# A DLRM tower: two more one-hot tables, fewer gathers and direct products, host-laid weights

### What does this kernel compute?

```python
e = jnp.stack([tbl_0[ids[:, 0]], ..., tbl_25[ids[:, 25]]], axis=1)
combined = jnp.concatenate([dense_features[:, None, :], e], axis=1)      # 512 x 27 x 128
interactions = jnp.einsum('bnd,bmd->bnm', combined, combined)
interactions_flat = interactions[:, _TRIU_I, _TRIU_J]                    # 351 pairs
z = jnp.concatenate([dense_features, interactions_flat], axis=1)
h = jnp.concatenate([z, r_dense_features], axis=1)                       # 607 columns
h = jnp.maximum(h @ W_top1 + b_top1, 0.0)                                # 512
h = jnp.maximum(h @ W_top2 + b_top2, 0.0)                                # 256
y = h @ W_top3
```

### What does the change do?

Features 22 and 25 become one-hot tables as well: nine tables in five phases of 1, 2, 2, 2 and 2, and 17 gathers a tile. Features are renumbered so that groups are contiguous in `feat_T`. The Gram has 24 slots (48 columns a matmul, six chunks of `pairs`), and three products a tile are left to VectorE. numpy now repeats the ids over 128 partitions (int16), pads the one-hot tables to eight rows a partition, lays `W_top1` as it stands in SBUF, and gives dense^T and the biases transposed. All loads but the gathers stay on SyncE's queue, in a new order, with the first table in two parts. Dense^T is both feature 0 and the moving operand of the dense matmuls of layer 1. The memory of `h1_T` and `h2_T` is now that of `stage`.

```diff
-NDIRECT = 7
+NDIRECT = 3
...
-ONEHOT = (9, 10, 14, 16, 17, 18, 20)
-FETCH_RUNS = (((21, 22, 23, 24),), ((19,), (25, 26)), ((8, 11), (12, 13)), ((0, 1, 2, 3),), ((4, 5, 6, 7),),
-              ((15,),))
-GROUPS_AFTER_PHASE = ((0, 1), (2, 3), (4, 5), ())
+ONEHOT_FEATURES = (9, 10, 14, 16, 17, 18, 20, 22, 25)
+FEATURE_AT = (0, 1, 2, 3, 4, 5, 6, 7, 8, 11, 12, 13, 15, 19, 21, 23, *ONEHOT_FEATURES, 24, 26)
+PHASES = ((0,), (1, 2), (3, 4), (5, 6), (7, 8))
+HALF = 2
+FETCH_GROUPS = ((25, 26), (12, 13, 14, 15), (8, 9, 10, 11), (1, 2, 3), (4, 5), (6, 7))
+GROUPS_IN_PHASE = ((), (), (), (), (5,))
+GROUPS_AFTER_PHASE = ((), (0, 1), (2,), (3, 4), ())
...
-N_WARM = 6
+N_WARM = 3
...
+            sp.dma_start(stage[:, 0, 0:HALF * P], tables_onehot[0, :, 0:HALF * P]).then_inc(first_half_in, 16)
+            sp.dma_start(stage[:, 0, HALF * P:], tables_onehot[0, :, HALF * P:]).then_inc(table_in[0], 16)
+            load_ids(1)
+            load_table(1)
+            load_table(2)
+            load_ids(2)
+            sp.dma_start(dense_T[:, :, :], dense_t[:, :, :]).then_inc(dense_t_in, 16)
+            load_table(3)
...
+                for part in (tbl_hi, tbl_lo):
+                    if part is tbl_lo:
+                        for k in GROUPS_IN_PHASE[v]:
+                            transpose_group(0, k)
+                    for c in range(n_oc):
+                        for e in es:
...
-                    nc.tensor.matmul(h1_at(t, m), w1_dense[:, 0, m * P:(m + 1) * P], feat_T[:, t, :, 0],
+                    nc.tensor.matmul(h1_at(t, m), w1_dense[:, 0, m * P:(m + 1) * P], dense_T[:, t, :],
...
-                if v == n_phase - 1:
-                    direct_pairs(0, 0, n_direct // 2)
...
-            direct_pairs(0, n_direct // 2, n_direct)
-            dve.wait_ge(wd_in, 32)
+            direct_pairs(0, 0, n_direct)
+            dve.wait_ge(w1_in, 16 * (N_CHUNK + 2))
+            dve.wait_ge(vec_in, 16)
...
-                    if t + 1 < nt - 1:
-                        e0 = DIRECT_BETWEEN * (u - t * n_gb)
-                        direct_pairs(t + 1, e0, e0 + DIRECT_BETWEEN)
+                if t + 1 < nt:
+                    direct_pairs(t + 1, 0, n_direct)
```

More of the change, by code:

```diff
@@ L29 @@
 I32 = mybir.dt.int32
+I16 = mybir.dt.int16
 ALU = mybir.AluOpType
@@ L55, with pair_row, w1_rows, dlrm_tower @@
 LAST_GROUPS = (4, 5)
-DIRECT_BETWEEN = 6
-VEC_PHASE = 1
-N_WARM = 6
-W1_AHEAD = 6
+N_WARM = 3
 PADS = Q - NF
-FETCH_GROUPS = tuple(tuple(n for run in group for n in run) for group in FETCH_RUNS)
-FETCHED = tuple(n for group in FETCH_GROUPS for n in group if n > 0)
+FETCHED = tuple(n for group in FETCH_GROUPS for n in group)
 DIRECT = (0, *range(NSLOT + 1, NF))
 DIRECT_PAIRS = tuple((i, j) for i in DIRECT for j in DIRECT if i < j)
-def dlrm_tower(nc, dense, ids, ids_onehot, tables, w1, b1, w2, b2, w3, out):
+N_CHUNK = NSLOT // 4
+N_PAIRS = NF * (NF - 1) // 2
+DIRECT_AT = tuple((N_CHUNK - 1 - e // (4 * PADS), Q * (e // PADS % 4) + NF + e % PADS)
+                  for e in range(len(DIRECT_PAIRS)))
+def pair_row(i, j):
+    i, j = sorted((FEATURE_AT[i], FEATURE_AT[j]))
+    return P + i * (2 * NF - 1 - i) // 2 + j - i - 1
+def w1_rows():
+    out = []
+    for i in range(1, NSLOT + 1):
+        c, p0 = (i - 1) // 4, Q * ((i - 1) % 4)
+        out.append((c, p0, pair_row(0, i)))
+        out.extend((c, p0 + j, pair_row(i, j)) for j in range(i + 1, NF))
+    out.extend((c, p, pair_row(i, j)) for (c, p), (i, j) in zip(DIRECT_AT, DIRECT_PAIRS))
+    assert len({row for _, _, row in out}) == len({(c, p) for c, p, _ in out}) == N_PAIRS
+    return out
+def dlrm_tower(nc, dense, dense_t, ids, ids_onehot, tables, tables_onehot, w1, w2, vec, out):
     batch, _ = ids.shape
     nt = batch // P
-    h1n = w1.shape[1]
+    h1n = w1.shape[2]
     h2n = w2.shape[1]
@@ L79, in dlrm_tower @@
     n_direct = len(DIRECT_PAIRS)
[L80 to L89, removed]
+    n_oc = tables_onehot.shape[2] // P
+    nh = len(ONEHOT_AT)
+    n_phase = len(PHASES)
+    n_products = 3
     n_stage, n_hi = 3, 2 * HS
     n_ring = n_oc + 4
[L92 to L117, removed]
+    assert sorted(FEATURE_AT) == list(range(NF)) and NSLOT % 4 == 0
+    assert sorted(ONEHOT_AT + FETCHED) == list(range(1, NF)) and batch == 512
+    assert all(n in FETCH_GROUPS[0] for n in DIRECT[1:])
+    assert n_direct <= 4 * PADS and m2 == 2
     with ExitStack() as ctx:
@@ L139, in dlrm_tower @@
         rows = sb("rows", [P, 2, len(FETCHED), P])
+        dense_T = sb("dense_T", [P, nt, P])
         feat_T = sb("feat_T", [P, nt, P, Q])
@@ L142, in dlrm_tower @@
         direct = sb("direct", [P, 2, P])
-        pairs = sb("pairs", [P, 2, nc_pair, P])
-        w1_pair = sb("w1_pair", [P, nc_pair, h1n])
-        w1_dense = sb("w1_dense", [P, 2, h1n])
+        pairs = sb("pairs", [P, 2, N_CHUNK, P])
+        w1_sb = sb("w1_sb", [P, N_CHUNK + 2, h1n])
+        w1_pair = w1_sb[:, 0:N_CHUNK, :]
+        w1_dense = w1_sb[:, N_CHUNK:, :]
         w2_sb = sb("w2_sb", [P, m1, h2n])
-        vec_rows = sb("vec_rows", [m1 + 2 * m2, P])
         vec_T = sb("vec_T", [P, m1 + 2 * m2])
@@ L151, in dlrm_tower @@
         w3_sb = vec_T[:, m1 + m2:m1 + 2 * m2]
-        h1_T = sb("h1_T", [P, m1, P])
-        h2_T = sb("h2_T", [P, m2, P])
+        h1_T = stage[:, 0, 0:h1n].rearrange("p (m b) -> p m b", m=m1)
+        h2_T = stage[:, 1, 0:h2n].rearrange("p (m b) -> p m b", m=m2)
         y_sb = sb("y_sb", [P, nt])
@@ L203, in dlrm_tower, with buffer_of, table_ready @@
         out_done = sem("out_done")
-        def phase_tables(v):
-            return min(HS, nh - HS * v)
+        def buffer_of(u):
+            return (u + n_phase) % 2
+        def table_ready(h, c):
+            return 1 if h == 0 and c < HALF else h + 2
         def fetched_count(k):
-            return sum(n > 0 for n in FETCH_GROUPS[k])
+            return len(FETCH_GROUPS[k])
         def rows_slot(n):
@@ L225, in copy_group @@
         def copy_group(copy, t, k):
[L227 to L233, removed]
+            group = FETCH_GROUPS[k]
+            return copy(feat_T[:, t, :, group[0]:group[-1] + 1].rearrange("d p n -> d n p"),
+                        ps_feat[:, k % 2, 0:len(group), :])
         def copy_onehot(copy, v, e, t0, t1):
-            return copy(feat_T[:, t0:t1, :, ONEHOT[HS * v + e]],
+            return copy(feat_T[:, t0:t1, :, ONEHOT_AT[PHASES[v][e]]],
                         ps_onehot[:, v % 2, e, t0 * P:t1 * P].rearrange("d (t p) -> d t p", p=P))
@@ L263, in load_ids @@
             def load_ids(v):
[L264 to L274, removed]
+                h0, h1 = batch * PHASES[v][0], batch * (PHASES[v][-1] + 1)
@@ new lines, in load_ids, with load_table, load_w1 @@
+                sp.dma_start(ids_all[:, h0:h1], ids_onehot[:, h0:h1]
+                             ).then_inc(ids_in[v], 16)
+            def load_table(h):
+                if h >= n_stage:
+                    sp.wait_ge(lo_ready, h - n_stage + 1)
+                sp.dma_start(stage[:, h % n_stage, :], tables_onehot[h, :, :]).then_inc(table_in[h], 16)
+            def load_w1(c0, c1):
+                for c in range(c0, c1):
+                    sp.dma_start(w1_sb[:, c, :], w1[:, c, :]).then_inc(w1_in, 16)
@@ L276, in _ @@
             sp.dma_start(idx[:, :], ids.rearrange("(p t) f -> p (t f)", t=nt)).then_inc(idx_in, 16)
             load_ids(0)
[L278 to L299, removed]
@@ new lines, in _ @@
+            load_ids(2)
+            sp.dma_start(dense_T[:, :, :], dense_t[:, :, :]).then_inc(dense_t_in, 16)
+            load_table(3)
+            load_ids(3)
+            sp.dma_start(dense_sb[:, :, :], dense.rearrange("(p t) d -> p t d", t=nt)).then_inc(dense_in, 16)
+            load_table(4)
+            load_w1(0, 1)
+            load_table(5)
+            load_ids(4)
+            load_w1(1, 2)
+            load_table(6)
+            load_w1(2, 4)
+            load_table(7)
+            load_w1(4, 5)
@@ L303, in _ @@
+            load_table(8)
+            load_w1(5, N_CHUNK + 2)
+            sp.dma_start(vec_T[:, :], vec[:, :]).then_inc(vec_in, 16)
             sp.dma_start(w2_sb[:, :, :], w2.rearrange("(m p) n -> p m n", p=P)).then_inc(w2_in, 16)
@@ L327, in _ @@
                     for n in group:
-                        if n == 0:
-                            continue
-                        c = t * NSPARSE + n - 1
+                        f = FEATURE_AT[n] - 1
+                        c = t * NSPARSE + f
                         pool.indirect_dma_start(
-                            rows[:, t % 2, rows_slot(n), :], None, tables[n - 1][:, :],
+                            rows[:, t % 2, rows_slot(n), :], None, tables[f][:, :],
                             bass.IndirectOffsetOnAxis(ap=idx[:, c:c + 1], axis=0),
@@ L341, in lookup_onehot @@
                     pe.wait_ge(onehot_copied, v - 1)
[L342 to L345, removed]
-                                                                   for e in es]
-                else:
```

(114 more changed lines are left out.)

72 lines of the change are left out of this document (24 added, 48 removed).

### Where does the old version spend its time?

How to read it: one execution, slowest core, us unless ns; L and a number is a source line. 1 busy time by engine, 2 the same in 40 slices (tenths; PEclk the granted TensorE clock), 3 DMA queues, 4 the chain that set the end, 5 groups by cost and what they waited for, 6 DMA issues and landing times.

```text
span 181.2 us, 2680 instructions
## 1 busy us (share of the span) xinstructions
PE 116.8 (64%) x997; PEld 97.2 (54%) x997; DVE 76.2 (42%) x297; ACT 65.5 (36%) x133; POOL 77.0 (42%) x85
## 2 busy tenths in 40 slices
PE   6489993993216585322166883212189999989794
PEld 5278872761112363211075772211189999988693
DVE  1599960800002940000069830000099749973802
ACT  7186995424101820000074340000081459143810
POOL 5777777777770047777500057777300000000000
PEclk9969997597555569655557997555556999999999
DMA  5998887482120002122200011221100000000000
GB/s 95 320 331 232 283 253 170 106 240 63 44 58 14 2 14 61 46 58 49 52 2 0 0 32 44 58 56 45 43 5 0 0 4 0 4 0 4 0 4 2
DMA packets 6682, 12.67 MB, mean 70 GB/s; under 512 B 2062, under 2 KB 3310, under 8 KB 6669
## 3 DMA queue, kind: packets, MB, share of 16 engines
q1 hardware_dynamic: 4237, 7.51, 14.4%
q0 software_dynamic: 2432, 4.99, 10.2%
HBM read 12.49 MB, written 0.00 MB: 69 GB/s over the span
## 4 chain that ended last, share of the span: by engine, by line
PE 31%; another core or an unknown queue 29%; DVE 19%; issue 13%; ACT 4%; DMA 3%; SPq 0%; DVEq 0%; ACTq 0%
DVE onehot L511 9%; PE ps_gram L403 8%; PE ps_h L433 8%; PE ps_h L460 5%; DVE tbl_lo L566 3%; PE ps_feat L373 3%; DMA ids_all<-in_ids_onehot 3%; ACT pairs L257 3%; DVE products L527 3%; DVE pairs L257 2%; PE ps_gram L359 2%; PE ps_h L420 2%; PE ps_feat L433 1%; ACT h_T L654 1%
## 5 line engine op out<-in xcount | busy, mean ns | idle before, releaser
L331 POOL DMA_INDIRECT rows<-in_tbl,idx x76 | 76.1, 1001 | 51.1 <-DVE direct L527 27.7
L403 PE MATMUL ps_gram<-feat_T 128*59 128x40 f32 x512 | 26.7, 241 | 36.0 <-issue 35.4
L403 PEld LDWEIGHTS ps_gram<-feat_T 128*59 128x59 f32 x512 | 22.0, 151 | 41.9 <-issue 41.9
L257 DVE COPY pairs<-ps_gram 27x80 f32<-27x80 f32 x64 | 18.8, 294 | 58.1 <-ACT pairs L689 26.8
L257 ACT COPY pairs<-ps_gram 27x80 f32<-27x80 f32 x64 | 19.0, 297 | 27.5 <-remote 24.1
L511 DVE TENSOR_SCALAR onehot<-ids_all,row_of 128x1024 fp32r<-128x1024 int32 (+1 forms) x28 | 17.3, 683 | 27.0 <-remote 22.0
L359 PE MATMUL ps_gram<-onehot,tbl_hi 128*128 128x512 f32 x56 | 20.2, 515 | 5.7 <-ACT tbl_hi L666 3.2
L230 ACT COPY feat_T<-ps_feat 128x128 f32<-128x128 f32 (+2 forms) x20 | 12.3, 690 | 28.3 <-PE ps_feat L373 20.1
L359 PEld LDWEIGHTS ps_gram<-onehot,tbl_hi 128*128 128x128 f32 x56 | 13.9, 254 | 11.5 <-issue 7.4
L433 PE MATMUL ps_h<-pairs,w_pair 128*128 128x128 f32 x140 | 17.8, 276 | 2.7 <-DVE pairs L257 1.5
L359 PE MATMUL ps_gram<-onehot,tbl_lo 128*128 128x512 f32 x56 | 16.1, 431 | 4.4 <-issue 2.4
(11 more groups left out here) (46 smaller groups left out, 87.7 us busy)
## 6 DMA issues: line engine op xcount, KB each, us to landing
stage<-in_tbl SPq DMA_DIRECT2D x7, 448.0 KB
ids_all<-in_ids_onehot SPq DMA_DIRECT2D x3, 512.0 KB, 5.3
rows<-in_tbl,idx POOLq DMA_INDIRECT x76
w_dense<-in_W_top SPq DMA_DIRECT2D x2, 256.0 KB
w_sb<-in_W_top SPq DMA_DIRECT2D x1, 512.0 KB
stage<-in_tbl SPq DMA_DIRECT2D x7, 52.0 KB
dense_sb<-in_r_dense_features SPq DMA_DIRECT2D x1, 256.0 KB
ids_all<-in_ids_onehot SPq DMA_DIRECT2D x1, 256.0 KB
```

The lines of the kernel that those rows point to most:

```text
L257: return copy(pairs[Q * r:Q * r + NF, t % 2, :, p0:p0 + GS * (GB - 1) + 1:GS], src)
L331: pool.indirect_dma_start(rows[:, t % 2, rows_slot(n), :], None, tables[n - 1][:, :], bass.IndirectOffsetOnAxis(ap=idx[:, c:c + 1], axis=0 ...
L403: last = nc.tensor.matmul(ps_gram[out0:out0 + half_rows, u % 2, q, :, 0:NSLOT], feats.rearrange("d g n -> d (g n)")[:, 0:half_rows], feats ...
```

### What were the times without the change?

| what | before |
|---|---|
| time, median of 3 | 186.71 us (185.56 to 187.54) |
| the profiled execution's own time | 183.02 us |
| its span | 181.2 us |
| TensorE matmul busy | 116.8 us (64%), 997 matmuls |
| VectorE, ScalarE busy | 76.2 us, 65.5 us |
| GpSimd busy | 77.0 us (42%), 85 instructions |
| mean granted clock of TensorE | 0.765 of full speed |
| chain that ended last | TensorE 31%, "another core or an unknown queue" 29%, VectorE 19%, "issue" 13% |
| GpSimd waiting for VectorE's direct products | 27.7 us, twice |
| HBM read | 12.49 MB |

### What was expected?

GpSimd's gathers were taken to set the pace: 186.7 - 10 (shorter runs) - 6 (third run sooner) - 2 (start) + 7 (two tables) - 3 (overlap) + 1 (tail) = 174 us, 8 times in 10 between 162 and 186.

### Did it help?

Change in run time: -9.2%.

| what | before | after |
|---|---|---|
| time, median of 10 runs each | 185.76 us (180.58 to 187.62) | 166.03 us (164.15 to 168.58) |
| ratio, with its 95% interval | | 0.908 (0.897 to 0.919) |
| the profiled execution, its span | 183.02 us, 181.2 us | 166.53 us, 164.4 us |
| first gather run | 38 gathers, 2.8 to 54.3 us | 34 gathers, 2.9 to 49.3 us |
| gap to the second run | 11.3 us | 5.3 us |

A ratio with an interval leaves disturbed runs out; one without is that of the medians, which for the change itself is 0.894.

The account below looks back on a forecast made before the run.

Parts of the forecast that it names:

- GpSimd's gather runs set the pace: Whole kernel: time is three gather runs (38, 19 and 19), the gaps between them, and a tail of some 50 us.
- Shorter runs: GpSimd's three gather runs: 8 of 76 gathers fewer, 5 us off the first run, 2.5 us off each other.
- The third run 6 us sooner: Between gather runs: 19 of 22 direct products per tile leave VectorE, so the third run starts about 6 us sooner.
- The first gap, 2 us longer by the sum: Before the second gather run: the sum's terms -2 (start), +7 (two more tables) and -3 (overlap).
- 7 us lost to the two more tables: One-hot phases: 32 more matmuls, about 10 us, partly inside the shorter first run; 5 to 8 us come back.
- 3 us saved by an overlap of the second run with the last phase: Second gather run: it overlaps the last one-hot phase, entered as -3 us in the sum.
- The start, 2 us: Kernel start: the first one-hot phase has one table and small id loads, saving about 2 us.
- The tail, 1 us: Behind the last gathers: wider Gram slots, sixth chunk, longer picks cost about 3 us; unstrided dense^T returns about 2.
- The strongest way to the other side: Last phase's 32 matmuls under the second run take 22 us, not 10; about 193 us. Slower by over 1%: 0.12.

### Why was the prediction right, and where its sum was off?

The forecast was 174 us (162 to 186) and the time is 166.03 us: inside, faster as forecast, by a larger step. The forecast's mechanism held; that its sum came within 8 us is in part luck, since two misses in it went opposite ways.

**The main cause: GpSimd's gather runs set the pace, and they became shorter and follow each other sooner.** In the traces the three runs became 10.1 us shorter and the two gaps between them 11.5 us, and the tail behind them 4.7 us longer: 16.8 us of the span. While the last two runs are issued the other engines crawl: in the kernel after TensorE issued 12 to 58 matmuls per ten microseconds beside them and 186 behind them. (Beside the gathers from 10 to 30 us there was no crawl: 48 matmuls per ten microseconds with TensorE busy throughout.) Three runs bear this out. With the 34 gathers of the last two tiles replaced by plain loads of the same size, the kernel took 134.57 us, and TensorE issued 151 and 187 matmuls per ten microseconds where it had issued 58 and 41 with gathers. With eight spare gathers put back, into memory that nobody reads, it took 0.948 of the time before in place of 0.908. With these and 19 products per tile put back together (one more than the change takes away), it took 1.018 (1.006 to 1.029) of the time before: the gain is gone. The Trainium skill, on its page "Perfetto Trace Analysis", section "DMA Instruction — SWDGE (GPSIMD)", says that the profiled end of such a DMA is when the last processor has written its descriptors, not when the data has moved. The trace agrees in so far as a gather of the last two runs is 0.94 to 0.95 us long on GpSimd whether its rows are used or go where nobody reads them; when the rows land no row here shows.

**Shorter runs, 10 us forecast for eight gathers fewer at 1.25 us each: right.** The runs shrank by 5.1, 2.5 and 2.5 us.

**The third run 6 us sooner, since the products leave VectorE: right in size.** The forecast said 19 of 22 per tile; it is 18 of 21. The gap ahead of the third run went from 16.4 to 10.9 us. With 22 products at their old places in the new kernel it was 17.6 us. The wait's row no longer names the products; by the code, what is left to wait for there are the transposes of the next tile.

**The first gap, 2 us longer by the sum: this failed.** Three terms of the sum fall there: 2 us saved at the start, 7 us lost to the two more tables, whose one-hot work was expected to outlast the first gather run, and 3 us saved by an overlap of the second run with the last phase. In the trace the gap became shorter, from 11.3 to 5.3 us (7.75 us in another execution of the same code). The sum put the products at nothing here, although GpSimd's wait ended with them in this gap too. With 22 products at their old places in the new kernel the gap was 10.3 us, so against these two executions they are worth 2.6 to 5.1 us; 18 at 0.21 us each would be 3.8 us (an estimate from their spacing in the timeline). With them back, the gap is about that of the kernel before, so the tables and what else changed added nothing to it that shows.

Here are the one-hot matmuls alone by stretch of ten microseconds (matmul and weight-load busy time and count, clock, DMA share, GB/s), before:

```profile
0.00:10.00 10.00, 0.41 (x1) 0.44 (x2) 0.95 0.79 222
10.00:20.00 10.00, 9.48 (x37) 7.38 (x37) 0.88 0.89 283
20.00:30.00 10.00, 6.49 (x29) 5.03 (x27) 0.97 0.82 233
30.00:40.00 10.00, 8.89 (x28) 7.00 (x28) 0.68 0.62 167
```

and after:

```profile
0.00:10.00 10.00, 4.24 (x9) 2.97 (x10) 1.00 0.77 241
10.00:20.00 10.00, 9.59 (x42) 7.57 (x42) 1.00 0.91 299
20.00:30.00 10.00, 9.81 (x44) 7.79 (x43) 1.00 0.90 306
30.00:40.00 10.00, 7.65 (x32) 5.38 (x30) 1.00 0.75 236
```

By 40 us the new kernel had issued 9 + 42 + 44 + 32 = 127 of them, the old one 1 + 37 + 29 + 28 = 95. The 32 extra matmuls fit into stretches that had stood partly idle or at a lower clock (0.68 against 1.00 from 30 to 40 us), and 18 fewer products stood ahead of the second run. That early lead is not the same in each execution: the kernel with bulk loads beside the later runs, whose code is the same up to there, had issued 110 by 40 us. Part of it may come from the layout of W_top1: done alone in the kernel before, it shortened the first gap to 3.9 us and took the time to 0.964. But the run with gathers and products undone keeps the laid weights and the two tables and is no faster than the kernel before, so these together come out even.

**The start, 2 us: the work did begin sooner** (nine matmuls by 10 us in place of one). It counts only through the first gap, and no run prices it.

**The tail, 1 us: mis-sized.** The forecast was 3 us for wider Gram slots, a sixth chunk and longer picks, less 2 for dense^T read without a stride. The tail grew by 4.7 us, from 52.3 to 57.0 us behind the last gather. The saving is in the trace (the eight dense matmuls of a tile take 0.89 us of the chain in place of 1.75); the costs were too low. More than half of the growth is the last tile's first layer. The picks of the last Gram and that layer, in busy time by stretch, before:

```profile
166.40:171.50 5.10, 3.99 (x75) 3.76 (x71) 4.83 (x17) 4.75 (x16) 0.00 (x0) 1.00 0.00 0
171.50:176.30 4.80, 4.75 (x42) 4.78 (x43) 0.04 (x2) 0.63 (x2) 0.00 (x0) 1.00 0.02 3
```

and after:

```profile
146.70:152.20 5.50, 3.08 (x73) 2.94 (x69) 5.25 (x17) 5.19 (x16) 0.00 (x0) 1.00 0.00 0
152.20:159.50 7.30, 7.26 (x50) 7.29 (x51) 0.02 (x1) 0.63 (x2) 0.00 (x0) 0.77 0.01 2
```

The picks are 0.4 us longer (96 elements in place of 80, 325 against 297 ns on ScalarE), TensorE was busy 3.08 of 5.5 us meanwhile and stood idle for 2.46 us right ahead of the layer (1.16 us before). The layer ran at a mean granted clock of 0.77 in place of 1.00, three microseconds of it at 0.50, which is 1.2 GHz: 7.3 us in place of 4.8. Some 0.9 us of that is the sixth chunk (48 matmuls on `pairs` in place of 40, an estimate by their number) and the other 1.6 us the clock, which the forecast did not have. That the longer idle time brought the clock down is not tested.

**The strongest way to the other side did not come.** It had the last phase's 32 matmuls under the second run at 0.7 us each, for 193 us; of the 19 us above the forecast only 12 were worked out. The run began at 54.55 us, and the phase's last 16 matmuls took 5.8 us beside it; the crawl set in only at 62 us, in the Gram. With the eight spare gathers put back it came in part: the last three of these matmuls took from 65.7 to 71.2 us.

So the mechanism held and two parts of the sum were mis-sized in opposite directions: around the first gap the sum had +2 us and the gap moved by -6.0 us; in the tail it had +1 us and the tail moved by +4.7 us. The spans moved by 16.8 us where the terms add up to 13 us; the medians moved by 19.7 us, mostly because the profiled execution of the kernel before, 183.0 us, lay 2.7 us under its median.

### What carries over to other kernels?

When several engines stand still at once and the profile names no releaser, look at what runs through that stretch on another engine: here the waits ended with GpSimd's gather runs, so the plan is the list of runs and of the gaps between them, and work on TensorE that replaces a gather may be nearly free, as the two tables were here together with the loads and layouts. Read such a gap from more than one execution: here it was 5.3 and 7.75 us with the same code. Price a suspected cost by adding a copy of it that nobody reads, and undo the suspected parts together to see whether they make up the whole. A part put back at another place in the order is not the part that was taken out: the same 19 products took the ratio of the medians from 0.894 to 0.989 in one place and to 0.943 in another.

### What did the runs show of the hardware that was not expected?

Beside a gather run the engines issue in steps. TensorE's timeline in the second run of the kernel after (start, length, instruction, idle time before):

```profile
62.92 0.32 PE L374 MATMUL ps_gram<-feat_T 128*59 128x48 f32 x4 [1.13 <-issue]
...
63.65 0.20 PE L374 MATMUL ps_gram<-feat_T 128*59 128x48 f32 x1 [0.40 <-issue]
...
64.36 0.30 PE L374 MATMUL ps_gram<-feat_T 128*59 128x48 f32 x2 [0.52 <-issue]
...
65.07 0.24 PE L374 MATMUL ps_gram<-feat_T 128*59 128x48 f32 x1 [0.41 <-issue]
...
66.49 0.45 PE L374 MATMUL ps_gram<-feat_T 128*59 128x48 f32 x3 [1.18 <-issue]
```

The starts are 0.7 us apart or twice that, while gathers start every 1.25 us. Why is open. It is not the number of bytes (plain loads of the same size let the engines run, though these also had another issuing engine and other addresses) and it is not lifted by other traffic (171.37 us with bulk loads beside the runs). It doesn't come with every gather either: from 10 to 30 us gathers went out at nearly the same pace (every 1.3 us) and TensorE issued 48 matmuls per ten microseconds. What starts the crawl, and what in the layout of W_top1 made the kernel before faster (0.964) while 30 loads in place of six cost the kernel after nothing that its time shows (0.896 beside 0.894), was not settled.
